# A fused cross-attention, self-attention and mixture-of-experts kernel: output and router weights centred, router scores taken from the unnormalised sum, ranks by a scan, gates on GpSimd, one split moved ahead of the slot table

## The edit

Wo is centred once: each of its rows loses its mean over the output columns, so that o @ Wo has mean zero, and for the last four tiles the mean is neither computed nor subtracted; their variance comes from a ScalarE Square with an accumulated sum. The router weights are centred once too, and x itself, not its normalised form, is transposed and multiplied by them; the scores lack the factor rstd, which changes neither the order nor the ratio test of the mask, and GpSimd multiplies the gap by rstd before the exponential. The normalised rows are still written, some of them after the top two are picked. The first two logit products move into the last units of attention. The running count over the 8 token tiles becomes a VectorE scan, and 16 matmuls of ranks and counts become 3. The gates and the two weight tiles are computed on GpSimd, the gates before the first gather in its order and the weights behind the second; the second table product stands after the second half of the first expert step. VectorE runs the subtraction of the first weight chunk while TensorE makes the table.

```diff
@@ -85,11 +85,12 @@
         Q_BANK = ((bank[2], bank[4], bank[5], bank[7]), (bank[7], bank[4], bank[5], bank[7]))
 
         NORM_BANKS = ((bank[7], bank[5], bank[7], bank[6]), (bank[2], bank[3], bank[4], bank[2]))
-        Y_OF = (bank[2:4] + bank[0:2], bank[0:2] + bank[6:8])
+        Y_OF = (bank[2:4] + bank[0:2], (bank[0], bank[1], bank[6], bank[4]))
         GATE, UP = (bank[0], bank[2]), (bank[1], bank[3])
         H_TURN, DOWN_OUT, X_TURN = bank[4:6], bank[6], bank[7]
-        C_TURN = bank[2:6]
-        LOGITS, RANKS, COUNTS, TABLE = bank[0], bank[2], bank[3], bank[4:6]
+        C_TURN = (bank[2], bank[3], bank[5], bank[2])
+        LOGITS, RANKS, COUNTS, TABLE = bank[7], bank[2], bank[3], bank[4:6]
+        RW_SUM = bank[0]
 
 
...
@@ -551,10 +571,71 @@
                 rows_of(from_row[:, s:s + 1], xg[s % 2], xn_rows.ap()).then_inc(xg_loaded[s % 2], 16)
 
             pool.wait_ge(x_stored[0], 16 * TB)
+            pool.wait_ge(xn_turned["c"], 1)
+            pool.wait_ge(xn_ready["c"], 1)
             rows_of(no_row[:], xg[0], x.rearrange("b s d -> (b s) d")).then_inc(gather_tried, 16)
-            for g in range(1, TB + 1):
-                power("y", g)
-                power("c", g)
+            for n, g in LAST_POWERS:
+                power(n, g)
+
+            weight_steps = [0]
+
+            def then(ins):
+                weight_steps[0] += 1
+                ins.then_inc(weight_step, 1)
+                pool.wait_ge(weight_step, weight_steps[0])
+
+            def gates():
+
+                G = nc.gpsimd
+                whole = [P, 2, NT, E]
+                gap, keep, beyond = r_gap[:], r_keep[:], r_limit[:]
+                tops = r_top[:].unsqueeze(3).broadcast_to(whole)
+                scores = logit[:].unsqueeze(1).broadcast_to(whole)
+                share, others = r_tmp[0][:], r_tmp[3][:]
+                shares = share.unsqueeze(1).broadcast_to(whole)
+                pool.wait_ge(tops_ready, 2)
+                then(G.tensor_scalar_mul(share, logit[:], JITTER))
+                then(G.tensor_scalar_mul(r_limit_top[:], r_top[:], JITTER))
+                then(G.tensor_tensor(gap, tops, scores, ALU.subtract))
+                then(G.tensor_tensor(keep, gap, r_limit_top[:].unsqueeze(3).broadcast_to(whole), ALU.subtract))
+                then(G.tensor_scalar(keep, keep, 0.0, None, ALU.is_gt))
+                for op in (ALU.subtract, ALU.add):
+                    then(G.tensor_tensor(beyond, gap, shares, op))
+                    then(G.tensor_scalar(beyond, beyond, 0.0, None, ALU.is_gt))
+                    then(G.tensor_tensor(keep, keep, beyond, ALU.mult))
+                then(G.tensor_scalar(keep, keep, -1.0, 1.0, ALU.mult, ALU.add))
+                pool.wait_ge(hots_ready, 1)
+                then(G.tensor_scalar(others, r_hot[:, 0], -1.0, 1.0, ALU.mult, ALU.add))
+                then(G.tensor_tensor(keep[:, 1], keep[:, 1], others, ALU.mult))
+                then(G.tensor_scalar_max(gap, gap, 0.0))
+                pool.wait_ge(norm_rstd["c"], TB + 1)
+                G.tensor_tensor(gap, gap, rstd["c"][:].unsqueeze(1).unsqueeze(3).broadcast_to(whole), ALU.mult).then_inc(route_gap, 1)
+
+            def weights():
+
+                G = nc.gpsimd
+                keep = r_keep[:]
+                pool.wait_ge(route_exp, 1)
+                then(G.tensor_tensor(keep, keep, r_exp[:], ALU.mult))
+                half, quarter = r_half[:], r_half[:, :, :, 0:2]
+                then(G.tensor_tensor(half, keep[:, :, :, 0:4], keep[:, :, :, 4:8], ALU.add))
+                then(G.tensor_tensor(quarter, half[:, :, :, 0:2], half[:, :, :, 2:4], ALU.add))
+                then(G.tensor_tensor(r_sum[:].unsqueeze(3), quarter[:, :, :, 0:1], quarter[:, :, :, 1:2], ALU.add))
+                flat = r_mult[:].rearrange("p n t -> p (n t)")
+                then(G.tensor_tensor(flat, r_sum[:].rearrange("p n t -> p (n t)"), minus_one[:], ALU.pow))
+                then(G.tensor_copy(pick_hi[:], r_mult[:]))
+                then(G.tensor_tensor(pick_lo[:], r_mult[:], f32(pick_hi[:]), ALU.subtract))
+
+            def place_weights():
+
+                pool.wait_ge(block_in, 1)
+                for f, part in ((2, f32(pick_hi[:])), (3, pick_lo[:])):
+                    nc.gpsimd.tensor_tensor(block_hot[:, :, f, :], f32(block_hot[:, :, 0, :]),
+                                            part.rearrange("p n t -> p (n t)").unsqueeze(2).broadcast_to([P, PICKS, STEP_COLS]),
+                                            ALU.mult).then_inc(weight_in, 1)
+
+            gates()
+
             def scatter(s):
                 pool.wait_ge(y_ready, s + 1)
                 if s >= 1:
@@ -569,6 +650,8 @@
             pool.wait_ge(from_ready, 1)
             gather(0)
             gather(1)
+            weights()
+            place_weights()
             pool.wait_ge(x_stored[1], 16 * TB)
             pool.wait_ge(to_ready, 1)
             for s in range(STEPS):
...
@@ -778,14 +864,26 @@
                     act.wait_ge(added, 16 * (s - 1))
                 nc.scalar.activation(y_blk[s % 2], DOWN_OUT[:, :], ACT.Copy, scale=row_weight[:, s:s + 1]).then_inc(y_ready, 1)
 
+            def y_square(i):
+
+                act.wait_ge(y_done, TB + i + 1)
+                if i >= 1:
+                    act.wait_ge(y_squared, i)
+                nc.scalar.activation(hid[:, 0, :], Y_OF[1][i][:, :], ACT.Square, scale=float(D) ** -0.5,
+                                     accum_out=y_var[:, i:i + 1]).then_inc(y_squared, 1)
+
             split_hi(0)
+            y_square(0)
             split_hi(1)
+            y_square(1)
+            y_square(2)
             xT_hi_tile("c", TB, C_TURN)
-            split_hi(2)
+            y_square(3)
             xT_hi_tile("c", TB + 1, C_TURN)
-            split_hi(3)
             xT_hi_tile("c", TB + 2, C_TURN)
             xT_hi_tile("c", TB + 3, C_TURN)
+            split_hi(2)
+            split_hi(3)
             act.wait_ge(route_gap, 1)
             nc.scalar.activation(r_exp[:], r_gap[:], ACT.Exp, scale=-1.0).then_inc(route_exp, 1)
             xg_hi_step(0)
...
@@ -920,6 +1018,16 @@
                     dve.wait_ge(xn_turned["a"], TB)
                     for t in range(TB, NT):
                         norm_tile("a", t, xn_ready["a"])
+                elif k == 7:
+                    dve.wait_ge(w_loaded, 48)
+                    V.tensor_reduce(wo_sum[:], wo_raw[:], AX_X, ALU.add).then_inc(wo_centred, 1)
+                elif k == 8:
+                    dve.wait_ge(wo_centred, 1)
+                    V.tensor_scalar_mul(wo_mean[:], wo_sum[:], -1.0 / D).then_inc(wo_centred, 1)
+                elif k == 9:
+                    dve.wait_ge(wo_centred, 2)
+                    for c in range(KD):
+                        V.tensor_scalar_add(wo_raw[:, c, :], wo_raw[:, c, :], wo_mean[:, c:c + 1]).then_inc(wo_centred, 1)
 
             def b_norm_part(k):
...
@@ -945,6 +1053,10 @@
                     dve.wait_ge(norm_rstd["b2"], 1)
                     for t in tiles:
                         b_last(t)
+                elif k == 11:
+                    dve.wait_ge(rw_summed, 1)
+                    V.scalar_tensor_tensor(rw_raw[:], RW_SUM[:, 0:E].unsqueeze(1).broadcast_to([P, KD, E]), -1.0 / D, rw_raw[:],
+                                           ALU.mult, ALU.add).then_inc(rw_centred, 1)
 
             def cross_step(g, k, landed, ahead2=True, ahead1=True, first=False):
                 if ahead2:
...
                 then(V.tensor_reduce(logit[:], LOGITS[:, 0:NT * 2 * E].rearrange("p (t r e) -> p t e r", r=2, e=E), AX_X, ALU.add))
                 for n, score in ((first, logit), (second, rest)):
-                    then(V.tensor_reduce(r_top[:, n, :], score[:], AX_X, ALU.max))
+                    V.tensor_reduce(r_top[:, n, :], score[:], AX_X, ALU.max).then_inc(tops_ready, 1)
+                    dve.wait_ge(tops_ready, n + 1)
 
                     then(V.tensor_tensor(cand[:], score[:], over_experts(r_top[:, n, :]), ALU.is_ge))
                     then(V.tensor_tensor(cand[:], cand[:], ranks, ALU.mult))
                     then(V.tensor_reduce(r_red[:, n, :], cand[:], AX_X, ALU.max))
                     then(V.tensor_tensor(r_hot[:, n], cand[:], over_experts(r_red[:, n, :]), ALU.is_equal))
                     if n == first:
-                        then(V.scalar_tensor_tensor(rest[:], r_hot[:, n], LOWEST, logit[:], ALU.mult, ALU.add))
-
-                V.tensor_tensor(chosen[:], r_hot[:, first], r_hot[:, second], ALU.add).then_inc(rank_in, 1)
-
-                then(V.scalar_tensor_tensor(magnitude[:], logit[:], -1.0, logit[:], ALU.mult, ALU.max))
-                for n in (first, second):
-                    top_b = over_experts(r_top[:, n, :])
-                    then(V.tensor_tensor(r_gap[:, n], top_b, logit[:], ALU.subtract))
-                    then(V.tensor_tensor(limit[:], magnitude[:], top_b, ALU.max))
```

(205 more changed lines are left out.)

20 lines of the change are left out of this document (13 added, 7 removed).

## The computation

```python
x = x + xattn(layernorm(x), ctx)                 # 8192 context rows per batch, gelu, no softmax
# self-attention, B=2, S=512, D=512, 8 heads, then its own norm of the output
a = layernorm(x); q, k, v = affine_norm(a) @ Wq, ...
o = softmax(q @ k.T * scale) @ v
y = o @ Wo
y = (y - mean(y)) * rsqrt(var(y) + 1e-5) * out_norm_w + out_norm_b
x = x + y
# mixture of experts: E=8, F=1024, 1024 tokens, top 2
h = layernorm(x)
scores = h @ router_w.T
m1 = max(scores); ind1 = argmax(scores)
mask1 = (m1 - scores) / maximum(abs(scores), m1) > 0.02
mult1 = softmax(where(mask1, -inf, scores))[ind1]
masked = where(onehot(ind1), -inf, scores)
m2 = max(masked); ind2 = argmax(masked)
mask2 = (m2 - scores) / maximum(abs(scores), m2) > 0.02
mult2 = softmax(where(mask2, -inf, masked))[ind2]
for e in range(E):
    g = silu(h @ w_gate[e].T) * (h @ w_up[e].T)
    out = out + dense_w[:, e:e + 1] * (g @ w_down[e].T)
x = x + out
```

## Where the time went without the edit

| | before |
|---|---|
| median of 3 runs | 1363.56 us (1362.41 to 1364.13) |
| profiled execution, its own time | 1360.59 us |
| span of its profile | 1358.9 us |
| mean granted TensorE clock | 0.984 |
| TensorE busy (matmul) | 1308.6 us (96%) |
| VectorE busy | 878.2 us (65%) |
| ScalarE busy | 682.8 us (50%) |
| GpSimd busy | 385.1 us (28%) |
| chain that ended last | PE 87%, DVE 8%, ACT 2%, issue 2% |
| PE busy, DVE busy, clock, 900 to 920 us | 14.50, 14.66 us, 0.65 |
| PE busy, DVE busy, clock, 920 to 940 us | 12.40, 16.91 us, 0.50 |
| PE busy, DVE busy, clock, 940 to 960 us | 17.73, 13.78 us, 0.91 |
| PE busy, DVE busy, clock, 960 to 1000 us | 40.00, 39.48 us, 1.00 |

### Profiler output for the unedited kernel

One profiled execution on the slowest core, in us unless ns is written; L12 is line 12 of the kernel. 1 busy time (PEld: TensorE's weight loads), 2 busy tenths in 40 slices (PEclk: granted clock), 3 DMA queues, 4 the chain that ended last, 5 costly groups with the idle time before them and its releaser, 6 DMA issues.

```text
span 1358.9 us, 18055 instructions
## 1 busy us (share of the span) xinstructions
PE 1308.6 (96%) x6012; PEld 1077.7 (79%) x6012; DVE 878.2 (65%) x1211; ACT 682.8 (50%) x939; POOL 385.1 (28%) x316
## 2 busy tenths in 40 slices
PE   6999999999999999999999998987999999999997
PEld 5888888888878888888886776776788888888886
DVE  5544444444586444444446848877999999999994
ACT  3333333333334333333335847731888778777874
POOL 2222222222255222222223637711232221112211
PEclk9999999999999999999999999986999999999999
DMA  7232222222222223222210000341335841466300
GB/s 256 94 106 107 96 93 93 93 93 93 93 94 94 93 93 106 106 97 93 93 62 1 1 1 0 132 159 58 131 98 172 306 158 26 153 217 214 91 9 0
DMA packets 51064, 138.38 MB, mean 102 GB/s; under 512 B 5440, under 2 KB 5952, under 8 KB 51008
## 3 DMA queue, kind: packets, MB, share of 16 engines
q1 hardware_dynamic: 45776, 127.17, 26.1%
q0 software_dynamic: 5232, 10.50, 3.7%
HBM read 223.63 MB, written 10.22 MB: 172 GB/s over the span
## 4 chain that ended last, share of the span: by engine, by line
PE 87%; DVE 8%; ACT 2%; issue 2%; DMA 0%; POOLq 0%; SPq 0%; POOL 0%; ACTq 0%; DVEq 0%
PE bank L1308 27%; PE bank L1310 27%; PE bank L1309 27%; PE bank L1316 4%; DVE activated L1065 1%; DVE probT_lo L1072 1%; ACT prob L725 1%; PE bank L1440 1%; DVE stats_b L827 1%; DVE q_o L1005 1%; PE bank L1542 1%; ACT probT_hi L719 1%; PE bank L1441 0%; DMA x_res<-in_x 0%; DVE xn L846 0%
## 5 line engine op out<-in xcount | busy, mean ns | idle before, releaser
L454 POOL TENSOR_TENSOR ctxN_lo<-ctxN_raw,ctxN_hi 128x512 fp32r<-128x512 f32 x128 | 165.7, 1294 | 504.0 <-DVE ctxN_hi L896 504.0
L902 DVE TENSOR_TENSOR hid<-bank,activated 128x512 f32<-128x512 f32 x128 | 88.4, 691 | 280.4 <-ACT activated L604 280.4
L604 ACT ACTIVATE activated<-bank 128x512 f32<-128x512 f32 x128 | 76.6, 598 | 356.6 <-PE bank L1310 356.6
L1308 PE MATMUL bank<-xT_hi,ctxT_lo 128*128 128x512 f32 x512 | 200.7, 392 | 4.3 <-DVE ctxT_lo L889 4.3
L1308 PE MATMUL bank<-ctxN_hi,hidT_lo 128*128 128x512 f32 x512 | 199.5, 390 | 1.0 <-POOL ctxN_lo L454 0.9
L1309 PE MATMUL bank<-xT_lo,ctxT_hi 128*128 128x512 f32 x512 | 199.9, 391 | 0.0
L1310 PE MATMUL bank<-xT_hi,ctxT_hi 128*128 128x512 f32 x512 | 199.9, 390 | 0.0
L1309 PE MATMUL bank<-ctxN_lo,hidT_hi 128*128 128x512 f32 x512 | 199.2, 389 | 0.0
L1310 PE MATMUL bank<-ctxN_hi,hidT_hi 128*128 128x512 f32 x512 | 199.2, 389 | 0.0
L988 DVE TENSOR_TENSOR gu_lo<-raw,gu_hi 128x2048 fp32r<-128x2048 f32 x69 | 156.1, 2289 | 9.6 <-ACT gu_hi L662 5.5
L1308 PE MATMUL bank<-gu_hi,xT_lo 128*128 128x512 f32 x376 | 150.0, 399 | 4.1 <-issue 2.3
(11 more groups left out here) (222 smaller groups left out, 2389.6 us busy)
## 6 DMA issues: line engine op xcount, KB each, us to landing
raw<-in_gate_up SPq DMA_DIRECT2D x69, 1024.0 KB
ctxT_raw<-in_ctx_turned SPq DMA_DIRECT2D x64, 512.0 KB, 3.9
ctxN_raw<-in_ctx_rows SPq DMA_DIRECT2D x64, 512.0 KB, 4.7
wo_raw<-in_gate_up SPq DMA_DIRECT2D x23, 1024.0 KB
xn<-in_down SPq DMA_DIRECT2D x23, 1024.0 KB
x_res<-in_down SPq DMA_DIRECT2D x23, 1024.0 KB
out_x<-x_res SPq DMA_DIRECT2D x8, 256.0 KB, 2.2
xn_rows<-xn SPq DMA_DIRECT2D x8, 256.0 KB, 2.0
```

What stands on the lines that cost most here:

```text
L454: nc.gpsimd.tensor_tensor(ctxN_lo[:, k % 2, :], ctxN_raw[:, (k // 2) % 2, k % 2, :], f32(ctxN_hi[:, k % 2, :]), ALU.subtract).then_inc(ctx ...
L604: nc.scalar.activation(activated[:, k % 2, :], X1[k % 2][:, :], ACT.Gelu_apprx_tanh).then_inc(gelu_done, 1)
L902: V.tensor_tensor(hid[:, k % 2, :], X1[k % 2][:, :], activated[:, k % 2, :], ALU.mult).then_inc(hid_done, 1)
L1308: nc.tensor.matmul(out_ap, l_lo, r_hi, start=start and i == 0, stop=False)
```

## Forecast, written ahead of the run

TensorE bounds outside the routing; from last output product to first expert product, mostly VectorE's dependent operations. Terms -6.3, -1.6, -0.4, +1.0, +0.7, +0.5 sum to minus 6.1 us, gates on GpSimd taking back a little: 1357.5 us, range 1353 to 1362.5.

## On the chip

Change in run time: -0.47%.

| | before | after |
|---|---|---|
| median of 5 runs | 1362.79 us (1362.41 to 1364.13) | 1357.16 us (1355.02 to 1357.73) |
| ratio, 95% interval | | 0.9953 [0.9939, 0.9966] |
| profiled execution, its own time | 1360.59 us | 1357.16 us |
| span of its profile | 1358.9 us | 1355.2 us |
| GpSimd busy | 385.1 us | 404.5 us |

The kernel became 5.6 us faster (0.47%). The two profiled spans differ by only 3.7 us: the profiled execution of before took 1360.59 us and was itself faster than any of the five timed ones.

A forecast was written before the change was run, and what follows sets the result against it.

The forecast's parts named there:

- The last four tiles: From last output product to logit reduction: without mean subtraction and with the second norm off the path, logits near 909.4, minus 6.3 us.
- The ranks: From chosen to blocks, 3.96 us: a scan, three normalisations and three matmuls should need 2.3, minus 1.6 us.
- The table product out of the gather's wait: Second table product of 3.61 us leaves the wait for the first gather, which takes nearly as long: minus 0.4 us.
- The first expert step: The second table product returns inside this step, partly in an idle gap, but holds the transpose of h: plus 1.0 us.
- The clock: With fewer products in the wait, the TensorE clock may come back later: plus 0.7 us.
- Centring Wo: Done on VectorE during cross-attention: plus 0.5 us.
- The way to slower: 16 GpSimd gate operations at 1.29 us each delay the first gather 8.5 us, about 1366 us; chance of slower 0.08.

## Looking back

### Why the prediction was right, and which of its terms were off

**The main cause.** The kernel became 5.6 us faster (1362.79 to 1357.16 us) mainly because the second norm of the last four attention tiles no longer stands between x and the router. Scores are taken from x itself, so the transpose starts when x is made; statistics, rstd on GpSimd and normalisation of a tile run beside it. With nearly that alone changed the kernel took 1359.61 us against 1362.19 of the kernel before, 2.6 us less, and behind the logits it was no faster than that kernel. With only that undone it took 1363.31 us against 1362.48: nothing was left of the gain. These 6.2 us over the changed kernel are more than the norm alone, as that run kept 32 logit products behind its last transpose where the kernel before has 16, which is up to 3.4 us at 0.213 us each (an estimate). So the two runs put what the norm's place is worth between about 2.6 and 6.2 us, and the estimate speaks for the lower end. The statistics by ScalarE's Square are the second part: with them undone, 1359.28 us, 2.1 us more than the changed kernel.

**The last four tiles, minus 6.3 us foreseen, minus 3.4 measured.** The mechanism held, the size did not. The prediction had put the last output product near 902, the last x near 904.7 and the logits near 909.4; they came at 903.69, 905.68 and 912.30. From the product to the logits it was 15.53 us and became 8.61, minus 6.9, where minus 8.1 was foreseen. So 1.7 of the 2.9 us missed lie ahead of the product and 1.2 behind it.

Ahead of it, two logit products and a transpose had been counted (16 router matmuls of 0.11 us and 4 transposes, about 2.2 us), and the stretch from the first softmax unit to the last output product did grow by about that, from 171.72 us to 174.20 (174.3 in the three runs with the same work there, 172.53 in the run without the two early logit products). There was no term for the sum of the router weights, 8 small fp32 matmuls in the middle of cross-attention, where TensorE is the bound engine:

```profile
435.27 0.95 PE L1492 MATMUL bank<-rw_raw,ones 128*128 128x8 f32 x8
```

The shift between the two profiles steps there from +0.18 to +1.08 us and stays. The step is firm, but the place of the last output product in one profile is not: in the changed kernel and the six runs, whose work is nearly the same up to there, the first softmax unit began anywhere from 728.3 to 731.0 us.

Behind it, the last x came even sooner than foreseen (1.99 us after the product instead of 2.7), and VectorE was no longer what the logits waited for. TensorE was: it worked through 32 logit products from 906.91 on without a gap, and the last 16 of them ran at the half clock, 0.213 us from start to start instead of 0.111, which is 1.6 us.

**One expectation on the way was wrong.** Before the runs I held that VectorE's busy time per tile was what mattered, and that the norm undone alone would cost about 1 us. It cost 6.2. The norm is a chain over two engines (statistics, GpSimd power, normalisation), and the transposes stood behind it: the last one started 7.3 us after the last output product instead of 2.8.

**The ranks, minus 1.6 us foreseen, minus 1.6 measured** (3.96 us from chosen to blocks, then 2.38). Put back alone, the 16 matmuls lengthened that stretch by 1.7 us, but the kernel took 1357.67 us, 0.5 more than the changed one, within the scatter of both. The gain in the stage is shown, that in the whole time is not. Nor is the stage as short as it could be: VectorE runs the three late normalisations in it, and in the run without them it took 1.56 us. That is 0.8 us of the norm still on the chain.

**The table product out of the gather's wait, minus 0.4 foreseen, minus 0.1 measured.** From from_row to the transpose of the gathered rows it was 4.60 us and is 4.47, now as a plain wait for the DMA (4.51 us of idle TensorE). The product had hidden behind the gather.

**The first expert step, plus 1.0 foreseen, about plus 0.8 measured**: the lead of 4.46 us at the first expert product is 3.7 at the end. The 16 table matmuls now take 1.86 us ahead of the transpose of h. **The clock, plus 0.7 foreseen,** came to 0.2: from the first expert product to the end of the first half step it took 8.6 us before and 8.8 after. The full clock was back 5.0 us after that product before and 5.4 after; in the six other profiles it took 3.2 to 5.6 us, and with the 16 rank products back 3.2 in one and 4.1 in the other, so single profiles do not show what sets this moment. **Centring Wo, plus 0.5 foreseen, cost nothing**: its reduction of 2.28 us and four subtractions of 0.48 fell into VectorE's idle time, and the two profiles stay 0.23 us apart across them.

**Not foreseen: 0.6 us given back between blocks and from_row** (8.59 us, then 9.22), because VectorE runs beside the gates on GpSimd. The product of two small SBUF tiles took 0.52 us beside them and 0.22 with the gates back on VectorE; the reduction behind it, which reads one tile, took 0.22 in both. The Trainium skill, "VectorE: DVE Perf Modes", section "Two Vector instructions with no wait between them", says that a Vector operation with two SBUF inputs reads the second through an interface that it shares with GpSimd; by that rule the reduction is untouched, and these two rows agree with it. The price is not fixed. The same product took 0.36 us in two other runs with the gates on GpSimd and 0.23 in the two with the norm back, and the stretch took 8.89 to 9.22 us in the five kernels with the gates there, 8.50 to 8.59 in the three without. A few one-input operations were slower as well (one of 16 columns took 0.30 instead of 0.18 us). The gates on GpSimd still pay: with them back on VectorE the kernel took 1358.35 us, 1.2 more.

**The way to slower did not come.** The fear was that GpSimd, busy with the gates, would hold up the first gather. It needed 1.29 us for each of the 16 gate operations. They took 0.25 to 1.16 us, 10.35 us in all with the gaps (914.48 to 924.83), and ended 2.2 us before the table was ready at 927.05. The room is small: with the norm put back the same 16 operations took 12.2 us, one of them 2.46, and ended 0.8 us after the table was ready (935.23 and 934.43), which just did not delay the gather (1.03 us from from_row to its start, 1.00 in the changed kernel).

**Luck.** The predicted 1357.5 us is close to the measured 1357.16 partly by luck: the profiles account for 3.7 us where the sum had 6.1, and the other 1.9 of the measured 5.6 us are a profiled execution of before that was faster than its timed ones. Where those lost the 1.9 us no profile shows. Their clock hints at it: the 43 executions of before timed beside the experiments took 1361.9 to 1365.1 us at a mean granted clock of 0.981 or 0.982 (19 of them) and 1359.5 to 1363.5 at 0.983 or 0.984 (20); the other four, at 0.985 or 0.986, took 1361.8 to 1362.7. The profiled one had 0.984, the five of the changed kernel 0.987 or 0.988. So part of the gain may be time at the half clock that neither profile holds; that was not tested.

### What to carry to other kernels

Where a norm feeds a projection whose use does not depend on scale (an argmax, a ratio test), project the raw sum with centred weights and apply rstd later: what it saves is the norm's chain over the engines, not only its busy time. The postponed norm still needs a wait that is long enough for it; here it stuck out by 0.8 us. Count what is moved ahead of the critical stage at full price whenever the stage it moves into is TensorE-bound, even 8 tiny matmuls. Work handed from VectorE to GpSimd beside a VectorE chain can slow that chain's operations; here a third of its worth was gone (0.7 of 2.2 us). And when one part is put back to find its worth, the order of work around it was made for the changed kernel and adds a cost of its own: add the part alone to the kernel before as well.

### What the runs showed of the hardware

- 8 fp32 matmuls of 8 columns moved everything behind them by 0.9 us at full clock, about the time of 8 router matmuls of 16 columns in fp32r (8 starts of 0.111 us).
- The granted clock fell to half while TensorE was busy with 16-column router matmuls one behind the other, without a gap (between 908 and 909 us in the changed kernel, 1.00 us busy of 1.00), and at another point of the same work in the run with the 16 rank products. Between these two profiles the stage differs by 1.35 us. The 16 products that ran at the half clock in the first cost 1.6 us more than at full clock.
- GpSimd took 2.93 or 2.94 us for one power of 128x16 elements in all seven profiles that have it, where its powers of 128x1 mostly took 0.55 and its two-input operations of 128x128 mostly 0.41 to 0.54. The cast of 128x16 behind it took 2.27 to 2.36 us in six of them, but this is not the price of a cast: in the run with the 16 rank products the same cast took 0.20 us and the subtraction behind it 2.15 instead of 0.22. About 2 us fell on one or the other; the cause was not tested. Both were off the path here:

```profile
933.12 2.94 POOL L625 TENSOR_TENSOR r_mult<-r_sum,minus_one 128x16 f32<-128x16 f32 x1
936.13 2.32 POOL L626 CAST pick_hi<-r_mult 128x16 fp32r<-128x16 f32 x1
```
